# Third experts' hash from two features, norms shared among three engines, third attention's norms inside experts' units, and the last experts reordered

## The diff under test

1. `a1`: statistics of groups 0 to 2 are taken in the `f0` units of the next group; POOL makes root, normal rows and the residual's bias, group by group, into a buffer of its own (`nrow1`). Transposes of groups 0 and 1 go into `f0`'s groups 2 and 3, those of groups 2 and 3 into the first group of the attention, and the first query matmul goes ahead of `f0`'s last down projection. The last group's sum and statistics come between the first maxima.
2. `a2`/`f2`: POOL writes the normal rows of `a2` group 1 and `f2` groups 0 and 1, ScalarE those of `f2` groups 2 and 3. The hash takes the two features from X, the mean and the root. Two small chains are shortened, and the copy of the ranks out of PSUM is dropped.
3. `f3`: gate logits are taken in three parts instead of two, the last in unit 6; the last group's output is turned, added and stored in two halves; SyncE's store of a group stands behind the gate load of expert 7 instead of that of expert 4.

```diff
+PARTS3 = [[slice(0, J)]] * (G - 1) + [[slice(0, J // 2), slice(J // 2, J)]]
+LOGITS3 = [slice(0, J), slice(J, 2 * J), slice(2 * J, T)]
 # SyncE
             for r in range(E, E * G):
                 gate_in(r)
-                if r % E == 4:
+                if r % E == E - 1:
                     stored(r // E - 1)
-            stored(G - 1)
+            for k in range(2):
+                sp.wait_ge(*at("f3_acc", G + k))
+                t = T - J + 2 * k
+                sp.dma_start(out...[:, t:t + 2, :], X[:, t:t + 2, :])
 # POOL
-            pow_rstd("a1")
+            def normal(name, g, dst=xn):
+                pool.wait_ge(*at(name + "_rstd", g + 1))
+                for t in range(J * g, J * (g + 1)):
+                    i = pool.tensor_scalar(dst[:, t, :], X[:, t, :], mv[:, t, 0:1], rstd[:, t:t + 1],
+                                           ALU.subtract, ALU.mult)
             for g in range(G):
-                residual_bias("a1", 1, g)
+                power("a1", g)
+                normal("a1", g, nrow1)
+                pool.tensor_tensor(X4(g), X4(g), boB[:, 1, :]..., ALU.add)
...
-            pow_rstd("a2")
-            pow_rstd("f2")
+            power("a2", 0)
+            power("a2", 1)
+            normal2("a2", 1)
+            power("a2", 2)
+            power("a2", 3)
+            power("f2", 0)
+            normal2("f2", 0)
+            power("f2", 1)
+            power("f2", 2)
+            power("f2", 3)
+            normal2("f2", 1)
+            pool.wait_ge(*at("f2_pooled", 2))
+            pool.wait_ge(*at("f2_acted", 2))
             dispatch("f2", rows2)
 # TensorE, f0 and a1
+                    if g >= 2 and e == 5:
+                        a1_tokens(g - 2)
...
             f0_down(G - 1, E - 2)
+            a1_queries(0)
             f0_down(G - 1, E - 1)
-            pe.wait_ge(*at("f0_x", G))
             narrow_attention()
...
-                turn("a1")
-                queries(0)
                 for g in range(G):
...
+                        elif j == 1:
+                            a1_tokens(2)
                     maxima_turned(g)
                     by_key(g, 0)
+                    if g == 0:
+                        a1_tokens(3)
 # TensorE, f3
             f3_rows(0)
+            f3_logits(1)
             f3_spread(0)
...
                 f3_up(n)
+                if n == 6:
+                    f3_logits(2)
...
                 if n == 5:
                     f3_tokens(3)
-                    f3_logits(1)
 # ScalarE
+            act.wait_ge(*at("f2_means", 1))
+            for g in range(2, G):
+                for t in range(J * g, J * (g + 1)):
+                    i = act.activation(xn[:, t, :], X[:, t, :], ACT.Identity, bias=gs[:, 5, t:t + 1],
+                                       scale=rstd[:, t:t + 1])
+                i.then_inc(sem("f2_acted"), 1)
 # VectorE, f0 and a1
+                    if e == 5 and not first:
+                        stats("a1", g - 1)
+                    if e == 6 and not first:
+                        moments("a1", g - 1)
...
-            f0_sum(G - 1)
-            for g in range(G):
-                stats("a1", g)
-            norm("a1")
...
                     for h in range(8):
                         maxima(g, h)
+                        if g == 0 and h == 1:
+                            f0_sum(G - 1)
+                        if g == 0 and h == 3:
+                            stats("a1", G - 1)
+                            moments("a1", G - 1)
                     in_two_parts(g)
+                    if g == 0:
+                        batch_rows()
 # VectorE, a2 and f2
             normal("a2", 0)
             a2_start(2)
-            normal("a2", 1)
             a2_start(3)
             normal("a2", 2)
             a2_add(0)
             normal("a2", 3)
             a2_add(1)
-            normal("f2", 0)
             a2_add(2)
-            normal("f2", 1)
             a2_add(3)
-            normal("f2", 2)
-            normal("f2", 3)
-            dve.wait_ge(*at("f2_ln", G))
-            c(dve.tensor_tensor(gs[:, 0, :], xn[:, :, 0], xn[:, :, 1], ALU.add))
+            dve.wait_ge(*at("f2_rstd", G))
+            dve.scalar_tensor_tensor(gs[:, 5, :], mv[:, :, 0], -1.0, rstd[:, :], ALU.mult, ALU.mult)
+            c(dve.tensor_tensor(tA[:, :, 0:2], X[:, :, 0:2], bc3(mv[:, :, 0], [P, T, 2], 2), ALU.subtract))
+            c(dve.tensor_tensor(tA[:, :, 0:2], tA[:, :, 0:2], bc3(rstd[:, :], [P, T, 2], 2), ALU.mult))
+            c(dve.tensor_tensor(gs[:, 0, :], tA[:, :, 0], tA[:, :, 1], ALU.add))
...
```

More of the change, by code:

```diff
@@ L69 @@
 HEADED = ["a0"]
-SIGNALS = {k: [(s, G) for s in STAGES] for k in ("st", "ln")}
+SIGNALS = {"st": [(s, G) for s in STAGES], "ln": [(s, G - 1 if s == "a2" else G) for s in STAGES if s != "f2"]}
 SIGNALS |= {k: [(s, G) for s in STAGES if s != "f2"] for k in ("xt", "xte")}
@@ L232, in build @@
         res1 = R2[:, 5568:5568 + T * D].rearrange("p (k n) -> p k n", k=T)
+        nrow1 = R2[:, 5568:5568 + T * D].rearrange("p (k n) -> p k n", k=T)
         srt2 = R3[:, 0:T * DW].rearrange("p (k n) -> p k n", k=T)
@@ L491, in _ @@
                 gate_in(r)
-                if r % E == 4:
+                if r % E == E - 1:
                     stored(r // E - 1)
-            stored(G - 1)
-            sp.wait_ge(*at("stored", 16 * G))
+            for k in range(2):
+                sp.wait_ge(*at("f3_acc", G + k))
+                t = T - J + 2 * k
+                sp.dma_start(out.rearrange("b (j p) d -> p (b j) d", p=P)[:, t:t + 2, :], X[:, t:t + 2, :]
+                             ).then_inc(sem("stored"), 16)
+            sp.wait_ge(*at("stored", 16 * (G + 1)))
         @block.gpsimd
@@ L597, in _ @@
             c(pool.tensor_scalar(maskf[:, :, :], maskf[:, :, :], MASKED, None, ALU.mult))
-            pow_rstd("a1")
-            for g in range(G):
-                residual_bias("a1", 1, g)
+            def normal(name, g, dst=xn):
[3 more added lines that the diff above has]
+                                           ALU.subtract, ALU.mult)
+                i.then_inc(sem(name + "_ln"), 1)
+            for g in range(G):
+                power("a1", g)
+                normal("a1", g, nrow1)
+                pool.wait_ge(*at("a1_ln", g + 1))
+                pool.tensor_tensor(X4(g), X4(g), boB[:, 1, :].unsqueeze(1).to_broadcast([P, J, D]),
+                                   ALU.add).then_inc(sem("a1_xb"), 1)
             def dispatch(name, rows):
@@ L614, in returned @@
                     ).then_inc(sem(name + "_yst"), 16)
[L616 to L621, removed]
             def dispatch1(g):
@@ L643, in _, with normal2 @@
                 returned("f1", 2 * u + 1, srt1, res1, outs1)
-            pow_rstd("a2")
-            pow_rstd("f2")
+            def normal2(name, g):
+                pool.wait_ge(*at(name + "_rstd", g + 1))
+                for t in range(J * g, J * (g + 1)):
+                    i = pool.tensor_scalar(xn[:, t, :], X[:, t, :], mv[:, t, 0:1], rstd[:, t:t + 1],
+                                           ALU.subtract, ALU.mult)
+                i.then_inc(sem(name + "_pooled"), 1)
+            power("a2", 0)
[11 more added lines that the diff above has]
+            pool.wait_ge(*at("f2_acted", 2))
             dispatch("f2", rows2)
@@ L798, in _, with a1_tokens, a1_queries @@
             pe.wait_ge(*at("consts", NCONST))
-            def turn(name):
-                for g in range(G):
[L803 to L808, removed]
+            def a1_tokens(g):
+                pe.wait_ge(*at("a1_ln", g + 1))
+                if g == 2:
+                    pe.wait_ge(*at("a1_qe", 1))
+                else:
+                    pe.wait_ge(*(at("a1_xte", g) if g else at("f0_cte", 2)))
+                for j in range(J):
+                    i = pe.transpose(b4(7)[:, j, :], nrow1[:, J * g + j, :], ident[:, :])
+                i.then_inc(sem("a1_xt"), 1)
+            def a1_queries(g):
+                if g >= 2:
+                    pe.wait_ge(*at("a1_rc", g - 1))
+                pe.wait_ge(*at("a1_xte", (2, G, G, G)[g]))
+                mm(bank[7], w4T[:, 0, :], xnT[:, g, :]).then_inc(sem("a1_q"), 1)
             def attention(name, keys, vals):
@@ L879, in rows @@
                     return slice(32 * r, 32 * r + 32)
[L881 to L885, removed]
                 def half_scores(g, h):
@@ L969, in narrow_attention @@
                     if g + 1 < G:
-                        queries(g + 1)
+                        a1_queries(g + 1)
                     by_key(g, 2)
@@ L1216, in a2_tokens @@
                 mm(b4(g)[:, :, :], onesr[:, :], rowc[0:1, g, :].unsqueeze(1).to_broadcast([1, J, P]), True, False)
-                pe.wait_ge(*at("a2_ln", g + 1))
+                pe.wait_ge(*(at("a2_pooled", 1) if g == 1 else at("a2_ln", max(g, 1))))
                 if g >= 2:
@@ L1321, in f3_tokens @@
                 pe.wait_ge(*(at("f3_xte", g) if g else at("a3_pte", G)))
+                if g == 2:
```

(69 more changed lines are left out.)

18 lines of the change are left out of this document (8 added, 10 removed).

## What the kernel has to compute

```python
def _layernorm(x, eps=1e-05):
    return (x - mean(x)) / sqrt(var(x) + eps)

# a1: 16 heads of depth 8, queries from the tokens, 77 keys and values from ctx
x = x + _L1_xattn_ref(ctx, ctx, _layernorm(x), ...)
# a2: a linear map of each token and a row for each batch
x = x + (ln(x) @ W1.T + (ctx @ W2.T).sum / 77 + b)
# f2: experts picked by a hash of the first two features of the norm
h   = mod((ln(x)[:, 0] + ln(x)[:, 1]).astype(int32), 8)
sel = [h, mod(h + 1, 8)]
x = x + sum over e in sel of 0.5 * (relu(ln(x) @ W1[e] + b1[e]) @ W2[e] + b2[e])
# f3: top 2 of 8 experts by a softmax gate, and a shared expert
scores = softmax(ln(x) @ gate_w.T); top_scores, sel = top_k(scores, 2)
x = x + shared(ln(x)) + sum over sel of (silu(s*ln(x) @ w1) * (s*ln(x) @ w3)) @ w2
```

## Where the time went without the edit

| what | before |
|---|---|
| median of 3 executions | 693.81 us (692.98 to 700.52) |
| profiled execution, its own time | 695.52 us |
| its span | 693.8 us |
| mean granted TensorE clock | 0.883 |
| PE busy | 575.5 us, 83% |
| DVE busy | 425.4 us, 61% |
| ACT busy | 275.0 us, 40% |
| POOL busy | 204.3 us, 29% |
| POOL, subtract and multiply of one 128x128 tile (L619), mean | 796 ns |

### One profiled run, no edit

One profiled execution on the slowest core, in us unless ns is written; L12 is line 12 of the kernel. 1 busy time (PEld: TensorE's weight loads), 2 busy tenths in 40 slices (PEclk: granted clock), 3 DMA queues, 4 the chain that ended last, 5 costly groups with the idle time before them and its releaser, 6 DMA issues.

```text
span 693.8 us, 10628 instructions
## 1 busy us (share of the span) xinstructions
PE 575.5 (83%) x3342; PEld 380.6 (55%) x3349; DVE 425.4 (61%) x1182; ACT 275.0 (40%) x596; POOL 204.3 (29%) x204
## 2 busy tenths in 40 slices
PE   7999998788895888886899256899993777999996
PEld 5778887645553423323479035399992452444442
DVE  3869999879778625669212498124554577355443
ACT  6664455676553234431042311056661352322221
POOL 7333444400001400124515334547883111000000
PEclk9999999998898578999799575899997679899998
DMA  7583000590000000003311200300002000023330
GB/s 225 153 238 83 1 1 1 180 306 0 1 1 0 0 1 1 1 1 92 106 39 38 76 1 27 99 1 12 19 19 72 0 1 0 1 89 126 107 81 25
DMA packets 45104, 38.67 MB, mean 56 GB/s; under 512 B 4531, under 2 KB 35975, under 8 KB 45063
## 3 DMA queue, kind: packets, MB, share of 16 engines
q1 hardware_dynamic: 43015, 33.89, 16.7%
q0 software_dynamic: 2048, 4.26, 1.8%
HBM read 28.13 MB, written 10.01 MB: 55 GB/s over the span
## 4 chain that ended last, share of the span: by engine, by line
PE 67%; DVE 16%; ACT 5%; DMA 4%; issue 4%; POOL 3%; SPq 0%; DVEq 0%; ACTq 0%; POOLq 0%
PE bank L689 61%; DVE st L1793 3%; POOL rows L607 2%; PE bank L824 2%; DVE xr L1810 2%; ACT R L1418 1%; DMA grpque<-gated 1%; DVE mv L1800 1%; DVE R L2101 1%; DMA work<-outs 1%; ACT work L1560 1%; DMA R<-rows 1%; DMA outs<-R 1%; PE bank L807 1%; DVE ve L1803 1%
## 5 line engine op out<-in xcount | busy, mean ns | idle before, releaser
L689 PE MATMUL bank<-work,R 103*32 103x512 f32 (+1 forms) x392 | 117.7, 609 | 6.8 <-DVE work L2493 5.3
L689 PE MATMUL bank<-m2T,work 128*128 128x128 f32 x696 | 96.9, 287 | 5.9 <-ACT accb L1619 4.4
L689 PEld LDWEIGHTS bank<-m2T,work 128*128 128x128 f32 x696 | 87.7, 198 | 14.4 <-issue 6.8
L689 PEld LDWEIGHTS bank<-work,R 103*32 103x32 f32 (+1 forms) x392 | 42.6, 153 | 65.5 <-issue 49.6
L541 POOL TENSOR_TENSOR rstd<-ve,nhalf 128x4 f32<-128x4 f32 x24 | 25.6, 1080 | 156.7 <-DVE ve L1803 156.7
L1788 DVE TENSOR_SCALAR m2T<-R 128x512 f32 (+1 forms) x47 | 26.9, 574 | 64.6 <-PE bank L689 64.6
L689 PEld LDWEIGHTS bank<-R,work 128*128 128x128 f32 (+2 forms) x480 | 53.9, 188 | 10.7 <-issue 5.5
L689 PE MATMUL bank<-work,m1T 128*128 (+1 forms) x376 | 57.6, 298 | 1.5 <-ACT work L1645 1.5
L689 PE MATMUL bank<-R,work 128*128 128x128 f32 (+2 forms) x480 | 55.7, 286 | 3.3 <-DVE X L1892 2.3
L1695 ACT ACTIVATE work<-bank,b1T 128x128 f32<-128x128 f32 x156 | 44.5, 368 | 26.8 <-PE bank L689 26.8
L1759 ACT ACTIVATE work<-bank 128x512 f32<-128x512 f32 x36 | 21.5, 597 | 79.0 <-PE bank L689 79.0
(11 more groups left out here) (362 smaller groups left out, 991.5 us busy)
## 6 DMA issues: line engine op xcount, KB each, us to landing
R<-in_L_ffn_W SPq DMA_DIRECT2D x2, 2048.0 KB, 9.4
grpque<-gated SPq DMA_DIRECT2D x12, 256.0 KB, 3.4
work<-gated SPq DMA_DIRECT2D x12, 256.0 KB, 3.9
vwd<-R SPq DMA_DIRECT2D x4, 616.0 KB
R<-vwd SPq DMA_DIRECT2D x4, 576.0 KB, 4.6
R<-rows SPq DMA_DIRECT2D x8, 264.0 KB, 3.8
work<-outs SPq DMA_DIRECT2D x8, 256.0 KB, 3.7
R<-in_L_ffn_w SPq DMA_DIRECT2D x3, 512.0 KB, 5.9
```

The lines of the kernel that those rows point to most:

```text
L689: return pe.matmul(o, l, r, start=start, stop=stop)
```

## A guess before measuring

The prediction took TensorE to bound the kernel inside experts and attention, with chains of waits through VectorE and POOL between stages. Terms of 12, 3 and 5 us sum to 20, some given back: 675 us, between 668 and 683.

## Timing with the edit

Run time went down by 3.5%.

| what | before | after |
|---|---|---|
| median of 4 executions | 697.16 us (692.98 to 701.32) | 672.24 us (668.65 to 676.67) |
| ratio, 95% interval | | 0.9646 [0.9541, 0.975] |
| profiled execution, its span | 693.8 us | 674.9 us |
| mean granted TensorE clock | 0.883 | 0.888 |
| PE busy | 575.5 us, 83% | 572.0 us, 85% |

The kernel is 3.5% faster, some 25 us. Ratios and their intervals leave out executions in which the chip ran in a slower state, so they can differ a little from the ratio of the medians.

The account below looks back on a forecast made before the run.

Parts of the forecast that it names:

- The gap ahead of the second attention: Between `f0` and `a1`: scores follow the last down projection at once, closing 15.7 us of standing alone; net 12 us.
- The hash and its norms: In `a2` and `f2`: normal rows leave VectorE and the hash starts when the last root is there; net 3 us.
- The failed step: Ahead of the hash: taking normal rows off VectorE also brings the last statistics forward by about 1.7 us.
- The scatter's start: In `f2`: POOL's and ScalarE's rows end before the scatter's indices do; no size of its own.
- The store behind a later gate load: In `f3`: store behind expert 7's load removes VectorE's 2.67 and 3.22 us waits, TensorE losing about 1.8 each; 3.5 us.
- The gate logits: In `f3`: logits moved away from the spot where their eviction is awaited give 1 us.
- The halved tail: At the end of `f3`: the last group's output in halves gives 0.5 us.
- POOL beside VectorE slowing both: In `f0` and the attention's first group: slowed VectorE, transposes awaiting POOL's rows could lose 5 us per group; near 696 us.

## Looking back

### Why the time came out near the forecast, and which steps missed

The main cause of the measured outcome, 24.7 us less (ratio 0.9646), is that TensorE no longer stands still or runs slowly in two places. First, the last experts, `f3`: that part of the change alone made the kernel 14 us faster (ratio 0.9793, 0.9705 to 0.9881). Second, the gap between the first experts, `f0`, and the second attention, `a1` (the title calls it the third), closed by moving norms, transposes and the first queries into the experts' units: that part alone made it 8 us faster (0.9882, 0.9778 to 0.9986). The part in `a2` and `f2` brought nothing (1.0029, 0.998 to 1.0079). The three add up to about 21 us, and the interval of the whole, 17 to 32 us, holds that. The forecast time, 675 us, was near the measured 672.24 us partly by luck: its 20 us were made up of 12, 3 and 5 us, where the parts measured 8, 0 and 14, and it was counted from a median of 693.81 us, where a fourth execution put the kernel before at 697.16.

- **The gap ahead of the second attention, forecast at 12 us net.** The mechanism was right: the gap of 15.7 us is gone, and last down projection, first query product and first scores follow each other without a wait. With this part alone the experts ended 2.5 us later and the scores began 13.2 us earlier (220.2 against 233.4 us), at a clock like that of before. Timed, the part is worth 8 us (1 to 15), so 12 is neither shown nor excluded. In the trace after, scores began only 7.3 us earlier, as the experts of that execution ran at a granted clock of 0.78 over 145 to 205 us, against 0.90 with the part alone and 0.88 before. The same code ran 5.9 us quicker in the other execution, so the inserted work is not the cause of this.
- **The hash and its norms, forecast at 3 us.** The failed step: "taking normal rows off VectorE also brings the last statistics forward by about 1.7 us". The last statistics wait for sums that need TensorE's products, and these ran at half clock: eight products took 1.92 us against 1.06 before. Measured from the first sum of `a2`, the last root came 26.8 us later after and 24.3 us before. What was saved behind the root (1.0 us from its end to the row numbers) did not make up for that: the stretch took 34.5 us in the traces of after and of that part alone, and 33.0 us in the five without the part. With the four rows of `a2` that POOL had taken back on VectorE the clock still stayed at half, the stretch took 34.0 us and the kernel 690.8 us (0.9972, 0.9934 to 1.0009). Why the clock does not rise there is open; in that last trace TensorE had also been idle for 13.7 us ahead of `a2`, against 12.9 before.
- **The scatter's start.** The forecast held that the rows of POOL and ScalarE are done before the row numbers, and they were. Still the first scatter came 1.04 us after the row numbers' instruction began, against 0.46 before, with waits on POOL that had long been met; this small cost was not in the sum, and its cause was not tried.
- **The store behind a later gate load, forecast at 3.5 us.** Right in mechanism: with the store moved alone the kernel was 5 us faster (0.9929, 0.9878 to 0.998). VectorE's waits of 2.7 and 3.2 us for a gate vanished. TensorE had lost 1.3 and 1.9 us by them, 3.2 us together, and not 1.8 in each; the forecast left out the slow matmuls behind the second (0.54 us each, against 0.43, 1.7 us in all). These stood in three of the five traces with the store in its old place.
- **The gate logits, forecast at 1 us. This is the mis-sized term.** With the logits in three parts instead of two, and one of VectorE's sums of `a3` moved ahead, the kernel was 9 us faster (0.9871, 0.983 to 0.9911), and `f3` up to the transpose of the later gates 6.6 us shorter (42.8 to 36.2 us). Of these, 1.9 us were gained ahead of the logits, where TensorE had waited 0.83 and 2.07 us; the forecast did not name these waits. The other 4.7 us lie at the logits: the forecast counted the wait of 0.69 us and little for the clock. 24 small products behind that wait took 3.94 us, while the granted clock fell from 1.00 to 0.50, and the four down products behind them took 0.94 us each, against 0.54 with the logits in smaller parts and other work ahead of them. Granted clock over the 14 us around them: 0.76 before, 1.00 with the edit. Whether the wait or the number of small products in a row pulled the clock down was not tried apart. The page before had this slice of `f3` at a clock of 0.8 between two of 0.9, which the forecast did not price.
- **The halved tail, forecast at 0.5 us:** 5.4 us from the start of the last down product to the end, against 6.0 before.
- **POOL beside VectorE slowing both,** the forecast's strongest way to no gain, was there but small. POOL's rows in the experts took up to 1.55 us a tile, median 0.91, against 0.79 later in the same trace. One of VectorE's 32 clamps took 1.53 us, where their median is 0.42, and one of its products 1.74 us, where their median is 0.68. TensorE waited for no row of POOL there, but 1.84 us behind that product, in a place where the trace before has a wait of 1.53 us.

The Trainium skill, in "TensorE: Matmul & The Clock Gate", section "HAM oscillation — how this bites in real kernels", says that gaps in TensorE's work make its clock fall again, and that such a kernel pays for the return to full speed each time. The rows here agree only in part: behind a wait of 1.88 us for a late gate the down products took 0.54 us each, against 0.43 in steady work, but behind one of 1.80 us in another trace they took 0.44, and at the logits the clock fell while TensorE was busy, with a wait of only 0.69 us ahead of them.

### What to carry to other kernels

Where TensorE stops for under a microsecond, read the durations of the next ten matmuls as well as the wait: around 24 small gate products the wait was 0.69 us, and with them split and partly moved the same steps took 4.7 us less. Taking steps off the engine that looks busy in a chain brings nothing if that engine also waits for products, so follow the last statistic back to what releases it before counting. Before two traces are subtracted, compare the granted clock over a stretch that the change leaves alone: here one execution's low clock in the experts hid 5.9 us. And where one edit moves two things, time them apart, or 1.9 of 6.6 us go to the wrong one.

### What the runs showed of the hardware that was not expected

- With an equal sequence and spacing of TensorE's first steps in `a2`, after an idle time of 12.9 and 13.7 us, the granted clock rose from 0.50 to 1.00 some 6 us after the first transposes in the kernel before, and was still 0.50 after 12 us in the kernel with the hash's part and `a2`'s rows on VectorE (transposes 0.66 against 1.11 us).
- The clock fell from 1.00 to 0.50 within 24 products of 128x8 outputs, with TensorE busy all the while behind a wait of 0.69 us. Sixteen such products without a wait ahead of them ran at 1.00 throughout.
- The same wait for a late gate, 1.7 to 2.0 us, was followed by slower matmuls in three traces (18 in 9.69 us) and not in two (7.99 us).
- The clock granted to the same code differs from one execution to the next: 0.78 and 0.90 over 145 to 205 us with the same `f0`, with 5.9 us between the ends of that stage. Over the whole of after, the mean granted clock was 0.888 and 0.899 in the two longer executions (676.67 and 675.47 us) and 0.902 in the two shorter (669.0 and 668.65 us).
- POOL's subtract and multiply of a 128x128 tile took 0.79 us with VectorE at other work and up to 1.55 us beside VectorE's experts, and a 128x512 product of VectorE took 1.74 us beside POOL's 128x512 sum, against 0.68. The Trainium skill, in "GPSIMD Engine Reference", section "1. Specifications", says that POOL shares its SBUF interfaces with VectorE, and that VectorE's instructions with two SBUF inputs or in a two-port mode contend with it; the longer rows agree, though no run here takes the two apart.
